# A recurrence of 32 steps: transposed rows times U and then T, in place of a matrix K formed ahead

## The diff under test

A step no longer uses K. It forms R = XT' U (`chain_r`), ScalarE evicts R, and `chain_e` multiplies T by R. `k_transposed`, its eviction and the shifted rows go. Eta and the bias are loaded as one element and one row, and TensorE spreads them over the partitions by products with ones, in place of loads that address every partition. The lists of all four engines are in a new order; their beginnings are shown.

```diff
-        eta_col = sb("eta_col", [P, 1])
+        eta_one = sb("eta_one", [1, 1])
+        b_row = sb("b_row", [1, D])
+        ones = sb("ones", [1, P])
...
-            sp.dma_start(b_col[:], bkv[0, D:2 * D].rearrange("(p o) -> p o", o=1)).then_inc(attn_params_loaded, 16)
...
-            def shift_xn(u):
-                xn_written(pool, u)
-                g.tensor_scalar(xs[u][:], xn[u][:], SHIFT, None, ALU.add).then_inc(xs_done, 1)
...
-            def evict_kt(u):
-                act.wait_ge(kt_psum, u + 1)
-                s.activation(KT[u][:], pq(u)[:, 0:len(UNITS[u]), :], ACT.Identity).then_inc(kt_done, 1)
+            def evict_r(b, j):
+                act.wait_ge(r_psum, b * GC + (j + 1))
+                s.activation(R[:], ps_y[j][:, 3, :], ACT.Identity).then_inc(r_done, 1)
...
-            act.dma_start(eta_col[:], eta.partition_broadcast(P)).then_inc(eta_loaded, 16)
+            act.dma_start(eta_one[:], eta).then_inc(eta_loaded, 16)
+            act.dma_start(b_row[:], bkv[:, D:2 * D]).then_inc(eta_loaded, 16)
...
             s.activation(table_probe[:], neg_half[:], ACT.Silu)
-            scale_masks()
             evict_xt(0)
             sum_weights()
+            scale_masks()
+            shift_weights()
             evict_xt(1)
-            shift_weights()
+            copy_ut()
+            copy_wvt()
+            evict_nsq(0)
             write_xn(2)
-            evict_nsq(0)
-            copy_ut()
+            evict_r(0, 0)
...
             def scale_eta():
-                dve.wait_ge(eta_loaded, 16)
-                v.tensor_scalar(neg_c[:], eta_col[:], -2.0 / (BATCH * D), None, ALU.mult).then_inc(c_scaled, 1)
+                dve.wait_ge(spread_psum, 1)
+                v.tensor_scalar(neg_c[:], ps_down[:, 0, 0:1], -2.0 / (BATCH * D), None, ALU.mult).then_inc(c_scaled, 1)
+                v.tensor_scalar(b_spread[:], ps_down[:, 1, 0:1], BIAS_SCALE, None, ALU.mult).then_inc(b_scaled, 1)
...
             x_mean_var(0)
+            add_eps(0)
+            negated_means(0)
             x_stats(1)
-            add_eps(0)
             x_mean_var(1)
-            negated_means(0)
+            write_first_xn(0)
             add_eps(1)
             negated_means(1)
+            x_stats(2)
+            subtract_weights()
+            x_mean_var(2)
             scale_eta()
-            write_first_xn(0)
-            x_stats(2)
             write_first_xn(1)
...
+            def spread_params():
+
+                pe.wait_ge(consts, 7)
+                pe.wait_ge(eta_loaded, 2 * 16)
+                mm(ps_down[:, 0, 0:1], ones[:], eta_one[:], start=True, stop=True)
+                mm(ps_down[:, 1, 0:1], b_row[:], ones[:, 0:1], start=True, stop=True).then_inc(spread_psum, 1)
...
+            def chain_r(b, j):
+                n = b * GC + j
+                u, i = place(n)
+                pe.wait_ge(xt_done, u + 1)
+                if n == 0:
+                    pe.wait_ge(ut_ready, 1)
+                    pe.wait_ge(wv_ready, 1)
+                reached(pe, u_updated, n)
+                reached(pe, y_done, n + 1 - GC)
+                mm(ps_y[j][:, 3, :], XT[u][:, i, :], UT[:], start=True, stop=True).then_inc(r_psum, 1)
+
             def chain_e(b, j):
                 n = b * GC + j
                 u, i = place(n)
-                pe.wait_ge(kt_done, u + 1)
-                if n == 0:
-                    pe.wait_ge(ut_ready, 1)
-                reached(pe, u_updated, n)
-                if n == 0:
-                    pe.wait_ge(wv_ready, 1)
-                reached(pe, y_done, n + 1 - GC)
-                mm(ps_y[j][:, 0, :], KT[u][:, i, :], UT[:], start=True, stop=False,
+                pe.wait_ge(t_done, u + 1)
+                pe.wait_ge(r_done, n + 1)
+                mm(ps_y[j][:, 0, :], TT[u][:, i, :], R[:], start=True, stop=False,
                    skip_group_check=True).then_inc(e_psum, 1)
...
-            def k_transposed(u):
-                pe.wait_ge(t_done, u + 1)
-                pe.wait_ge(xs_done, u + 1)
-                for j in pairs(u):
-                    last = mm(pq(u)[:, j, :], xs[u][:, j, :], TT[u][:, j, :], start=True, stop=True)
-                last.then_inc(kt_psum, 1)
...
             pe.wait_ge(consts, 1)
-            keep_warm(11)
+            keep_warm(10)
             x_transposed(0)
+            spread_params()
+            gram(0)
             keep_warm(1)
             x_transposed(1)
-            gram(0)
-            keep_warm(1)
-            gram(1)
             keep_warm(1)
             setup(0)
+            setup(1)
             n_squared(0)
-            setup(1)
+            gram(1)
+            t_first(0)
+            chain_r(0, 0)
             n_squared(1)
+            t_second(0)
             x_transposed(2)
-            t_first(0)
+            t_third(0)
             t_first(1)
             gram(2)
-            t_second(0)
+            chain_e(0, 0)
             t_second(1)
+            x_transposed(3)
             ffn_weights(0)
-            t_third(0)
+            chain_u(0, 0)
```

More of the change, by code:

```diff
@@ L620, in _ @@
-            evict_kt(3)
-            take_y(1, 0)
-            evict_kt(4)
+            evict_q(3)
+            square_x2(0)
+            evict_xt(5)
+            evict_r(1, 1)
+            write_xn(7)
+            evict_q(4)
+            evict_e(1, 1)
+            take_y(1, 0)
+            ffn_weights(2)
+            evict_x3hi(0)
             evict_nsq(5)
-            evict_x3hi(0)
+            take_y(1, 1)
+            evict_r(2, 0)
+            write_xn(8)
             evict_e(2, 0)
-            take_y(1, 1)
+            silu_tile(0, 0)
@@ L627, in _ @@
             evict_xt(6)
-            write_xn(8)
+            square_x2(1)
             take_y(2, 0)
+            evict_r(2, 1)
+            silu_tile(0, 1)
+            evict_q(5)
+            silu_tile(0, 2)
             evict_e(2, 1)
[L631 to L634, removed]
+            write_xn(9)
             evict_nsq(6)
+            write_xn(10)
+            evict_r(3, 0)
+            take_y(2, 1)
+            evict_x3hi(1)
@@ L649, in _ @@
[L649 to L653, removed]
+            evict_nsq(7)
+            silu_tile(1, 2)
+            evict_r(4, 0)
+            take_y(3, 1)
+            evict_xt(8)
+            evict_e(4, 0)
+            write_xn(12)
+            square_x2(3)
             evict_x3hi(2)
-            silu_tile(1, 2)
-            square_ffn(0)
-            evict_kt(6)
+            evict_r(4, 1)
+            evict_q(7)
+            square_ffn(1)
@@ L658, in _ @@
             evict_e(4, 1)
-            square_x2(3)
             take_y(4, 0)
+            evict_nsq(8)
+            write_xn(13)
             silu_tile(2, 0)
-            evict_nsq(8)
+            evict_xt(9)
+            evict_r(5, 0)
+            take_y(4, 1)
             silu_tile(2, 1)
             evict_e(5, 0)
[L665 to L668, removed]
+            write_xn(14)
+            evict_q(8)
             evict_x3hi(3)
             silu_tile(2, 2)
+            evict_r(5, 1)
@@ L671, in _ @@
+            square_x2(4)
             evict_e(5, 1)
-            evict_kt(7)
+            evict_nsq(9)
             take_y(5, 0)
-            square_ffn(1)
-            square_x2(4)
+            take_y(5, 1)
+            evict_r(6, 0)
+            evict_xt(10)
             silu_tile(3, 0)
             evict_e(6, 0)
+            square_x2(5)
             silu_tile(3, 1)
[L679 to L683, removed]
+            evict_q(9)
@@ L684, in _ @@
             silu_tile(3, 2)
-            evict_x3hi(4)
+            evict_nsq(10)
+            evict_r(6, 1)
             take_y(6, 0)
             evict_e(6, 1)
-            square_x2(5)
-            evict_kt(8)
+            evict_x3hi(4)
+            evict_xt(11)
+            write_xn(15)
+            square_ffn(2)
+            evict_r(7, 0)
+            evict_q(10)
+            take_y(6, 1)
+            evict_e(7, 0)
             silu_tile(4, 0)
-            square_ffn(2)
-            evict_nsq(10)
@@ L706, in _ @@
+            evict_r(8, 0)
+            write_xn(16)
+            take_y(7, 1)
+            evict_e(8, 0)
             silu_tile(5, 0)
             square_ffn(3)
-            take_y(7, 1)
+            evict_q(11)
             silu_tile(5, 1)
[L710 to L713, removed]
+            evict_nsq(12)
+            evict_r(8, 1)
             silu_tile(5, 2)
-            write_xn(15)
+            evict_xt(13)
+            evict_e(8, 1)
@@ L723, in _ @@
             silu_tile(6, 1)
[L724 to L727, removed]
+            evict_q(12)
+            evict_r(9, 1)
+            take_y(9, 0)
+            evict_nsq(13)
+            evict_e(9, 1)
+            evict_x3hi(7)
+            square_x2(8)
             silu_tile(6, 2)
-            evict_x3hi(7)
-            evict_xt(13)
-            take_y(9, 0)
+            evict_r(10, 0)
+            take_y(9, 1)
+            evict_xt(14)
@@ L747, in _ @@
             square_x2(9)
-            evict_kt(12)
```

(358 more changed lines are left out.)

592 lines of the change are left out of this document (250 added, 342 removed).

## What the kernel has to compute

```python
def step(W, inp):                       # scanned over 256 positions
    xt, vt = inp                        # 16 x 128 each; vt = xt @ Wkv[d:].T + bkv[d:]
    y = xt @ W.T
    err = y - vt
    gW = scale * (err.T @ xt)           # scale = 2 / (b * d)
    return (W - eta * gW, y)

x = x + layernorm(scan(step, W0, layernorm(x)))
n = layernorm(x)                        # w_* are int32 times 1/127
x = x + layernorm((silu(n @ w_gate.T) * (n @ w_up.T)) @ w_down.T)
```

## Baseline

| | us |
|---|---|
| median of 3 runs | 126.36 |
| time of the profiled execution | 126.3 |
| its span on the core | 124.6 |
| TensorE busy (weight loads, which overlap it) | 117.9 (115.6) |
| ScalarE busy | 99.8 |
| of it the commonest form of K's eviction, 14 of 128x256 | 5.4 |
| VectorE busy | 96.0 |
| GpSimd busy | 71.3 |
| of it the shifted rows `xs` | 13.8 |
| TensorE's idle time put down to a wait, in total | 1.9 |

### Its profile

How to read it: one execution, slowest core, us unless ns; L and a number is a source line. 1 busy time by engine, 2 the same in 40 slices (tenths; PEclk the granted TensorE clock), 3 DMA queues, 4 the chain that set the end, 5 groups by cost and what they waited for, 6 DMA issues and landing times.

```text
span 124.6 us, 3655 instructions
## 1 busy us (share of the span) xinstructions
PE 117.9 (95%) x1066; PEld 115.6 (93%) x1066; DVE 96.0 (77%) x391; ACT 99.8 (80%) x434; POOL 71.3 (57%) x131
## 2 busy tenths in 40 slices
PE   6979999999999999999999999999999999999960
PEld 6958999999999999999999999999999999888950
DVE  1599899989999788686898579675976887767840
ACT  0679979999998898999897778888688878897740
POOL 5448968877588449746646178624364434274260
PEclk9999999999999999999999999999999999999999
DMA  1456433300000011001001101000110101101112
GB/s 31 114 149 196 114 101 104 100 11 3 0 3 0 18 30 39 6 6 42 0 24 26 42 0 47 3 21 21 40 28 21 42 5 45 25 18 32 30 50 65
DMA packets 10242, 5.14 MB, mean 41 GB/s; under 512 B 880, under 2 KB 10224, under 8 KB 10224
## 3 DMA queue, kind: packets, MB, share of 16 engines
q1 hardware_dynamic: 9384, 4.59, 13.4%
q10 hardware_dynamic: 840, 0.33, 1.1%
HBM read 2.82 MB, written 2.10 MB: 39 GB/s over the span
## 4 chain that ended last, share of the span: by engine, by line
PE 88%; DMA 3%; ACT 2%; SPq 2%; DVE 1%; issue 1%; POOLq 0%; POOL 0%
PE ps_down L1358 16%; PE ps_ffn L1341 9%; PE ps_ffn L1343 8%; PE ps_y L1303 6%; PE ps_chain L1311 6%; PE ps_y L1315 6%; PE ps_tgn L1375 5%; PE ps_pq L1413 5%; PE ps_tgn L1382 5%; PE ps_pq L1391 4%; PE ps_ffn L1426 3%; PE ps_pq L1405 3%; PE ps_pq L1398 3%; DMA X<-L_attn_x_dram 3%; PE ps_tgn L1369 3%; SPq L294 1%
## 5 line engine op out<-in xcount | busy, mean ns | idle before, releaser
L342 POOL TENSOR_TENSOR rstd<-meansq,neg_half 128x2 f32<-128x2 f32 (+1 forms) x52 | 35.1, 679 | 41.6 <-ACT squares L475 40.9
L1358 PE MATMUL ps_down<-downT,h 128*128 128x128 f32 x174 | 24.0, 276 | 0.0
L1358 PEld LDWEIGHTS ps_down<-downT,h 128*128 128x128 f32 x174 | 21.6, 192 | 0.4 <-DVE X L972 0.3
L881 DVE SCALAR_TENSOR_TENSOR h<-ps_ffn,silu 128x256 f32<-128x256 f32 x45 | 18.6, 416 | 3.7 <-ACT silu L480 3.5
L480 ACT ACTIVATE silu<-ps_ffn 128x256 f32<-128x256 f32 x45 | 17.1, 384 | 3.6 <-PE ps_ffn L1343 2.6
L1341 PE MATMUL ps_ffn<-x3hi,gateT 128*128 128x256 f32 x45 | 15.8, 351 | 0.2 <-DVE h L881 0.2
L876 DVE SCALAR_TENSOR_TENSOR UT<-ps_chain,neg_c,UT 128x128 f32<-128x128 f32 x31 | 10.7, 346 | 5.6 <-PE ps_chain L1311 4.9
L358 POOL TENSOR_SCALAR xs<-xn 128x256 f32<-128x256 f32 (+1 forms) x17 | 13.8, 822 | 0.6 <-DVE xn L914 0.6
L348 POOL TENSOR_TENSOR rstd<-var,neg_half 128x2 f32<-128x2 f32 (+1 forms) x17 | 12.1, 714 | 3.3 <-DVE var L901 3.1
L501 ACT ACTIVATE xn<-X,shift,rstd 128x128 f32<-128x128 f32 x30 | 13.1, 493 | 0.0
L1303 PE MATMUL ps_y<-UT,TT 128*128 128x128 f32 x64 | 12.8, 282 | 0.0
(11 more groups left out here) (156 smaller groups left out, 344.6 us busy)
## 6 DMA issues: line engine op xcount, KB each, us to landing
X<-L_attn_x_dram SPq DMA_DIRECT2D x31, 64.0 KB
out_dram<-X SPq DMA_DIRECT2D x30, 64.0 KB
gate_i<-L_ffn_w_gate_dram SPq DMA_DIRECT2D x1, 192.0 KB, 3.0
up_i<-L_ffn_w_up_dram SPq DMA_DIRECT2D x1, 192.0 KB, 3.5
down_i<-L_ffn_w_down_dram SPq DMA_DIRECT2D x1, 192.0 KB, 3.7
out_dram<-X ACTq DMA_DIRECT2D x2, 64.0 KB
X<-L_attn_x_dram ACTq DMA_DIRECT2D x1, 64.0 KB
w_rows<-L_attn_W_dram ACTq DMA_DIRECT2D x1, 64.0 KB, 2.6
```

Source lines behind the costliest of these rows:

```text
L342: g.tensor_tensor(rstd[i][:, cols], meansq[i][:, cols], neg_half[:, js], ALU.pow).then_inc(rstd_done[i], 1)
L881: v.scalar_tensor_tensor(out=h[ffn_buffer(c)][t][:], in0=tile_bank(c, t)[:, GC:2 * GC, :], scalar=QSCALE * QSCALE * SQRT_D, in1=silu[ffn_b ...
L1358: last = mm(down_rows(c, j), h[ffn_buffer(c)][t][:, j, :], downT[:, t, :], start=(t == 0), stop=(t == HT - 1))
```

## A guess before measuring

The prediction took TensorE as the bound, its saturated middle unchanged, and summed 126.4 - 0.9 (earlier start) + 0.2 (new stalls) to about 125.6 us, range 124.4 to 127.6.

## Timing with the edit

The kernel now needs 1.4% more time.

The changed kernel takes 127.97 us, the median of 4 runs (127.67 to 128.84), against 126.34 us before: a ratio of 1.0143, interval 1.0119 to 1.0166. It is slower by 1.6 us.

A forecast was written before the change was run, and what follows sets the result against it.

The forecast's parts named there:

- the start: First 10 us: normalised rows go ahead of eta, work moves up by about 0.6 us; gain counted 0.6 to 1.2 us.
- the middle: TensorE's saturated stretch: 32 products off, 32 of the same size added, so neither longer nor shorter.
- new stops: In the steps, grown by one product and one eviction, about 1.4 to 2.05 us: 0.2 to 0.4 us of stalls allowed.
- my strongest way to slower: ScalarE's queue holds R's eviction back, TensorE stands about 0.1 us in each of 32 steps: 128.7 us; slower overall 0.28.

## Review

### Why the prediction was wrong

The forecast was 125.6 us, faster by 0.8 (its own terms, 126.4 - 0.9 + 0.2, add up to 125.7). The kernel took 127.97 us against 126.34, slower by 1.6 us and a little above the top of the range. Two of the three terms of the sum failed, the start and the middle, which it put at nothing, and the time lost on TensorE shows it. That is read from the distances of TensorE's records in the traces, here for the changed kernel with one warming product more, which took 127.85 us and runs at full pace early, as the kernel before does:

| stretch | forecast, us | found, us |
|---|---|---|
| the saturated middle (15 to 105 us) | 0 | 0.8 longer |
| the start (up to 15 us) | 0.9 shorter | 0.35 longer |
| new stops (found after 105 us) | 0.2 longer | 0.4 longer |

**The main cause, and the part that is shown: TensorE's new order puts full products behind short ones, and its saturated middle became longer.** The prediction said that 32 products less and 32 of the same size more leave the middle as long as it was. The count is right, the conclusion is not: a product's time depends on what ran before it. (The 0.10 us a record that it went by is an average over kinds that stand 0.06 to 0.12 us apart.) In the kernel before, a transposition mostly follows a short product of 64 columns:

```profile
74.23 0.41 PE L1398 MATMUL ps_pq<-TT,Nsq 128*66 128x64 f32 x4
74.47 0.39 PE L1369 MATMUL ps_tgn<-ident,xn 128*128 128x128 f32 x2
74.70 0.39 PE L1311 MATMUL ps_chain<-E,xn 128*128 128x128 f32 x2
```

L1398 is the short product, L1369 two transpositions, which leave one record each, and L1311 the full product; 0.39 us for the pair of records of the full product, and 0.22 us from its start to the next one. In the changed kernel:

```profile
49.82 0.40 PE L1408 MATMUL ps_pq<-TT,Nsq 128*66 128x64 f32 x4
50.05 0.44 PE L1313 MATMUL ps_y<-R,TT 128*128 128x128 f32 x2
...
51.47 0.39 PE L1325 MATMUL ps_y<-WvT,XT 128*128 128x128 f32 x2
...
52.84 0.40 PE L1415 MATMUL ps_pq<-Qs,Nsq 96*66 96x64 f32 x4
53.08 0.39 PE L1429 MATMUL ps_ffn<-ident,y 128*128 128x128 f32 x2
```

The full product at 50.05 us (L1313) stands right behind a short one (L1408) and takes 0.44 us, that at 51.47 us (L1325) does not and takes 0.39. Behind the short product at 52.84 us (L1415) stand two transpositions, and they take 0.39. By the starts of the records the second half of a full product comes 0.165 us after the first behind a product of 64 columns, and 0.111 us after it elsewhere; this holds in all 10 such places before and in all 20 after. The first transposition there has 0.116 us to the next record, against 0.109 elsewhere, in all but one place. Places with a transposition behind such a short product went from 18 to 9, places with a full product from 10 to 20, and gate_up products behind short groups of all kinds from 3 to 8, at 0.03 to 0.06 us each. Of the 0.8 us lost between 15 and 105 us, 0.6 to 0.7 us is lost behind short products. The kernel before with 14 pairs of transpositions moved from behind short products to ahead of them, and nothing else, took 127.25 us against 126.24: 1.0 us for a change of neighbours, with the same products in number and shape. In its trace 0.6 us of that is the neighbours' and 0.2 us one stop for a moved transposition. No run put the neighbours right in the changed kernel.

Likely, but only argued, is that the next product's weights don't load in time behind a stream that short. The loads' rows of the kernel before:

```profile
L1311 PEld LDWEIGHTS ps_chain<-E,xn 128*128 128x128 f32 x62 | 9.4, 191 | 0.1
...
L1398 PEld LDWEIGHTS ps_pq<-TT,Nsq 128*66 128x66 f32 x58 | 5.2, 139 | 0.0
...
L1369 PEld LDWEIGHTS ps_tgn<-ident,xn 128*128 128x128 f32 x29 | 3.2, 143 | 0.3 <-DVE xn L914 0.2 <-issue 0.2
```

191 ns for the weights of a full product, 139 for those of a short one, 143 for a transposition's: the loads that go well behind a short product are the shorter ones. The Trainium skill, "TensorE: Matmul & The Clock Gate", section "Back-to-back issue gap", says that in a stream of pairs of a load and a product the spacing is set by both. The 0.165 us against 0.111 for the same product fit that, but no run took the load apart from the product.

**The start gave nothing back.** I counted 0.6 to 1.2 us because the first normalised rows no longer stand behind eta. They came at 5.40 us in place of 5.51 in the profiled execution, since the first rows of x landed later (their statistics begin at 4.03 us, at 3.44 before). But an earlier arrival of these rows is not worth anything here: with eta and bias loaded as before and without the spreads they were written at 4.76 us, 0.75 us earlier than before the change, and the kernel took 127.99 us all the same. So what failed is the step from these rows to the start of the whole kernel. What does set it stays open. At 15 us the changed kernel is 0.35 us of useful work behind, not ahead, and a variant with the same start, at full pace already from 4.4 us in its trace, is 0.6 us behind, so a late pace is not the reason. Two things of the new lists can be seen: the second unit's rows, which now stand behind eta and the statistics of the third, came at 7.05 to 7.40 us in the five traces with the new order and at 6.69 to 6.77 in the three with the old one, and in TensorE's list both products that make U and the weights of v stand ahead of the first masked product (n_squared), where one did. No run took them apart. The first step did begin 3 to 4 us earlier, but a recurrence that isn't the limit gains nothing by an early start: TensorE has the same work left.

**The end costs 0.4 us, and the wait for U in the longer step is not what sets it.** I allowed 0.2 to 0.4 us for new stops, which is about right in size, and my strongest way to slower, a stop of 0.1 us in each of 32 steps because ScalarE holds R back, did not come: in the middle TensorE is put down as waiting nowhere for R. It is in the last step that TensorE stands. In the kernel before, from the last product of an update to the last E:

```profile
108.69 0.39 PE L1311 MATMUL ps_chain<-E,xn 128*128 128x128 f32 x2
...
109.11 0.35 DVE L876 SCALAR_TENSOR_TENSOR UT<-ps_chain,neg_c,UT 128x128 f32<-128x128 f32 x1 [0.44 <-PE ps_chain L1311]
...
109.81 0.39 PE L1303 MATMUL ps_y<-UT,TT 128*128 128x128 f32 x2
```

and with the change (and one warming product more):

```profile
108.54 0.39 PE L1321 MATMUL ps_chain<-E,xn 128*128 128x128 f32 x2
...
109.06 0.34 DVE L872 SCALAR_TENSOR_TENSOR UT<-ps_chain,neg_c,UT 128x128 f32<-128x128 f32 x1
...
109.32 0.60 DVE L968 SCALAR_TENSOR_TENSOR X<-ps_down,rstd,X 128x128 f32<-128x128 f32 x2
...
109.51 0.46 PE L1306 MATMUL ps_y<-UT,XT 128*128 128x128 f32 x2 [0.35 <-DVE UT L872]
...
109.98 0.94 PE L1368 MATMUL ps_down<-downT,h 128*128 128x128 f32 x6
110.00 0.28 ACT L509 ACTIVATE R<-ps_y 128x128 f32<-128x128 f32 x1 [0.19 <-PE ps_y L1306]
...
110.75 0.39 PE L1313 MATMUL ps_y<-R,TT 128*128 128x128 f32 x2
```

1.12 us from L1311 to L1303 before, 2.21 us from L1321 over U's update, R (L1306) and its eviction to E (L1313) after, and TensorE lost 0.77 us ahead of R and right behind it. That looks like the price of the longer step, but with R formed from constant weights, so that it waits for no update (and the kernel is not the recurrence), TensorE lost 0.76 us at the same place, now ahead of the product of `down` (L1368). That product writes the bank from which VectorE makes its results (L968), and it starts 0.06 us after VectorE is through with it in both: at 109.98 after 109.92 us, and without the wait at 109.74 after 109.68. After 105 us the kernel without the wait loses 0.37 us in place of 0.42. It took 127.32 us, 0.5 us less by the medians, but its trace shows that gain spread over the whole kernel and not at this place. So what holds TensorE last there is the bank that VectorE frees. In the new order the product of `down` for the group before ends 2.6 us ahead of this one (107.4 and 110.0 us), where it ended 4.0 us ahead of it (104.0 and 108.0 us), so VectorE has less time in between; that this makes the 0.4 us is argued, and no run moved it. Pushing the last R further back does cost: behind the first half of that product of `down` it came 1.5 us later, and the kernel took 129.08 us, 1.2 us more.

**One thing in the profile misled me after the result.** In the profiled execution of the changed kernel TensorE runs at half pace until 10.1 us, its records of a 128x128 product 0.21 us apart in place of 0.11, and one warming product less stood in the diff. It costs 0.9 us there. But with the warming product put back the kernel took 127.85 us against 127.97, and the kernel before with one less took 126.29 against 126.28. The late pace belongs to that execution, and not to the change.

So of 1.6 us, 0.8 are lost in the middle, 0.6 to 0.7 of them behind short products; 0.4 at the end, where TensorE waits last for a bank that VectorE frees; and 0.35 at the start by a part of the order that no run singled out. Against the forecast the start is the largest miss: 0.9 us that did not come and 0.35 us lost.

### What to carry to other kernels

Where TensorE is saturated, the order of its list is part of the work: count not only the products but which product stands behind a short one, and put transpositions there. A recurrence that is not the limit gains nothing from an earlier start. A wait that the profile names is not yet a cost: here, with the wait for U taken away, TensorE waited just as long for the next thing behind it. And before a feature of one profiled execution is taken for the cause, look at where that execution lies among the others.

### What the runs showed of the hardware

TensorE's pace rises at different times in executions whose start is nearly the same: in the traces of the changed kernel and its variants the distance of records falls from 0.21 to 0.11 us at 10.1, 6.3, 5.6, 6.3 and 4.4 us after the span's start, which is the ratio of the clock's two levels, 1.2 and 2.4 GHz; ahead of it TensorE had run products from 1.05 us on with few breaks. The granted clock of the first 10 us reads 1.00 in the rows all the same, before the change too, where the records stand 0.21 us apart until 5.5 us; so the pace of a start has to be read from the records, and that it is the clock is not shown. The Trainium skill, "TensorE: Matmul & The Clock Gate", section "What's actually happening", says that the number of matmuls at the lower clock varies from run to run for one kernel. The five traces, of one kernel and variants of it, fit that.

A full fp32 product's second half came after 0.165 us behind a product of 64 columns, 0.138 us behind one of 96 columns and 0.111 us behind a full one, to a few ns in almost every place.
